# Two heads on 128 partitions for the score operands, mask rows cast by DMA: an attention and experts block on 8 cores

## The chip, the cores and the metric
One Trainium2 chip, 8 NeuronCores, one program on all of them. Each core computes half of the rows of one of four sequences (blocks of 64 rows, alternating between the two cores of a pair) and shares nothing with the others while it runs. The metric is the device time of the slowest core, in microseconds. A core has the engines PE (TensorE), DVE (VectorE), ACT (ScalarE), POOL (GpSimd) and SP (SyncE, which only issues DMAs here).

## The reference
x is (4, 1024, 128) in float32. Two residual layers, with 16 heads of 8 columns:

```python
def _L0_attn_ref(x, Wq, bq, Wk, bk, Wv, bv, Wo, bo):        # on layernorm(x)
    q = feature_map((x @ Wq + bq).reshape(b, s, H, HD))      # exp(-y*y/2)
    k = feature_map((x @ Wk + bk).reshape(b, s, H, HD))
    v = (x @ Wv + bv).reshape(b, s, H, HD)
    coeff = jnp.sum(q * k, axis=-1, keepdims=True)
    return (coeff * v).reshape(b, s, H * HD) @ Wo + bo
...
# second layer, on layernorm(x): x = x + attention(layernorm(x, ln1)); x = x + moe_ff(layernorm(x, ln2))
scores = jnp.einsum('bqhd,bkhd->bhqk', q, k)                 # causal, t = 1024
scores = jnp.where(mask, -jnp.inf, scores)
attn = jax.nn.softmax(scores / np.sqrt(HEAD_DIM), axis=-1)
ctx = jnp.einsum('bhqk,bkhd->bqhd', attn, v).reshape(b, t, EMB)
...
h = jax.nn.silu(jnp.einsum('td,edh->eth', xf, w1)) * jnp.einsum('td,edh->eth', xf, w2)   # 8 experts, top 2, hidden 256
out = jnp.einsum('etd,te->td', jnp.einsum('eth,ehd->etd', h, w3), weight)
```

## The kernel before, in words
Four stages follow each other.

**Front (L1021 to L1082 on PE, stages of every engine run skewed by L416).** The 1024 rows go through in four chunks of 256. Per chunk: moments and norm_x on DVE (rsqrt on POOL, L505), a turn, three projections (L1035 to L1039), two squares and an identity on ACT (L928 to L933), square_sum (L654, DVE), an exponential, coeff (L1045), mix, mix_out, make_x1 (L668), the second norm (norm_x1, L695), a turn, and heads (L1065), which gives keys, queries and values. The lists `ACT_STAGES` and `DVE_STAGES` (L51, L53) set each engine's order; `clear` on ACT and `cast_hidden` on DVE are stages in them.

**Score operands.** Scores must be exact to about f32 with bf16 matmuls. So q and k are each split in three bf16 parts (part1 on ACT L951, rests on DVE L703, part2 on ACT L961, part3 on POOL L526) and six products of parts are stacked along the contraction: `kop` and `qop` hold for each of 16 heads 6 x 8 = 48 rows, then 8 mask rows (48 to 55), zeros to row 95 and 2 rows (96, 97) for the row maximum, of which `kop` holds -1. All of rows 0 to 95 are cleared first: `kop` by ACT (L908, eight pieces), `qop` by DVE (L625) and POOL (L511). The mask rows arrive in f32 (L432), are cast by DVE (L705 to L708) and spread over the heads by four DMAs on SP's queue (L449 to L453), which wait for all the clears and the cast (L445 to L448). Behind them in the same queue come the 24 loads of the parts (`load`, L440, called by `rows_of_half`, L455): per half of the sequence and part, each waits for the parts of that half only.

**Maxima and exponentials.** Queries are in two halves, heads in four groups of four (a context is a group and a half; `CONTEXTS`, L62). For each context a max unit (PE L1089 and L1095; DVE L715) computes scores with rows 0 to 95 into one of four ring banks and a DVE instruction reduces them to row maxima: 96 units, 64 of 512 columns and 32 of 256. The maxima are split in two bf16 parts, turned (L1098), copied by DVE (L753) and moved by one small DMA into rows 96 and 97 of `qop` (L461). Then exp units (PE L1115, ACT L974) compute the scores again, transposed, with 98 rows, so that the maximum is already subtracted, into one of three banks, and ACT takes the exponential. `EXPS` (L71) puts as many heads in a unit as fit in a bank of 512 columns: 80 units. POOL zeroes the diagonal blocks (select, L587) and PE multiplies by v on four column groups of 32 (pv, L1134), with a ones column for the sum. `vop`, v's operand, is cleared by POOL (L530).

**Experts (up L1184, down L1205).** Products in three f32r terms; starts when all exponentials are done (L1194).

The order of the work of the last two stages is written out ahead by a planner in Python, `work_order()` (L97). It keeps a clock for every engine with assumed durations (L194 to L268), takes at each step the unit that can start first, with small preferences (`MARGIN`, `LATER`), and every engine runs its share of that one list in order. `LATE_HALF` (L91) is the earliest planned time for maxima of the second half of the queries.

## Time and profile before

| | us |
|---|---|
| median of 3 runs, slowest core | 180.67 (179.99 to 189.35) |
| profiled execution, span of the slowest core (5) | 179.4 |
| spans of the other cores | 173.8 to 177.7 |
| busy on core 5: PE, DVE, ACT, POOL | 144.8, 121.7, 85.4, 58.9 |

The profiled execution's own device time is not listed apart from its span. Starts and durations in rows are microseconds from the span's start on core 5. PEclk is the granted TensorE clock, 1.00 for 2.4 GHz and 0.50 for 1.2 GHz. A DMA's row in SP's queue is its issue, not its flight; "x3" in such a row merges neighbours.

### The profile page before, as it was taken

How to read it: one execution, taken by the hardware profiler on the slowest of the kernel's cores; microseconds unless marked ns; L12 is line 12 of the kernel's file. 1: busy time of each engine (PE TensorE's matmuls, PEld its weight loads, DVE VectorE, ACT ScalarE, POOL GpSimd, SP SyncE). 2: the span in 40 equal slices, each digit the busy share in tenths (PEclk: the TensorE clock that was granted, in tenths of full speed). 3: DMA queues.
4: the chain of work that ended last, by engine and by line, in shares of the span. 5: the costliest groups of instructions: out<-in, count | busy, mean ns of one | idle time of the engine just before them, and what ended most of it. 6: DMA issues, size and time to landing. Idle time of an engine off the chain costs nothing.

```text
span 179.4 us, 3505 instructions; the slowest of 8 cores (173.8 to 179.4 us)
## 1 busy us (share of the span) xinstructions
PE 144.8 (81%) x1152; PEld 93.2 (52%) x1152; DVE 121.7 (68%) x444; ACT 85.4 (48%) x180; POOL 58.9 (33%) x106
## 2 busy tenths in 40 slices
PE   6633968645007869997999899999999999999993
PEld 2223846424002224443444444445446999999992
DVE  6937478761007977899788999970537687778663
ACT  8443667446500014554186376669787423333330
POOL 4663055579990007478004402210404010010000
PEclk9997599995555555798589999999999999999999
DMA  5489400434555510000500000000000000010001
GB/s 96 91 272 348 176 2 0 47 58 91 105 101 106 103 25 3 1 4 0 108 13 2 1 5 0 1 5 1 5 0 0 4 0 4 0 29 5 0 0 29
DMA packets 7430, 8.26 MB, mean 46 GB/s; under 512 B 963, under 2 KB 6595, under 8 KB 7029
## 3 DMA queue, kind: packets, MB, share of 16 engines
q1 hardware_dynamic: 7413, 8.05, 19.4%
q8 instruction: 9, 0.15, 0.3%
q14 instruction: 8, 0.07, 0.1%
HBM read 4.41 MB, written 0.26 MB: 26 GB/s over the span
## 4 chain that ended last, share of the span: by engine, by line
PE 60%; DMA 11%; issue 10%; DVE 9%; SPq 3%; ACT 3%; POOL 2%; DVEq 0%; ACTq 0%
PE ps L1201 13%; PE ps L1143 10%; PE ps L1095 10%; PE ps L1128 9%; PE ps L1216 8%; DMA kop<-kp 4%; DMA hidden_in<-hidden_rows 4%; DVE probs L695 2%; DMA qop<-maxrows 2%; POOL rr L507 2%; PE ps L1112 2%; SPq L443 1%; DVE unread L723 1%; PE ps L1053 1%; ACT probs L981 1%
## 5 line engine op out<-in xcount | busy, mean ns | idle before, releaser
L723 DVE CUSTOM_DVE_ANT_0 unread<-ps,hidden 128x512 bf16<-128x512 f32 (+1 forms) x96 | 52.9, 592 | 16.6 <-PE ps L1095 16.5
L981 ACT ACTIVATE probs<-ps 128x512 f32<-128x512 f32 (+1 forms) x80 | 40.7, 558 | 41.8 <-PE ps L1128 41.2
L1095 PE MATMUL ps<-kop,qop 96*128 96x512 bf16 (+1 forms) x96 | 34.3, 422 | 12.9 <-DMA kop<-kp 11.6
L591 POOL TENSOR_SCALAR_AFFINE_SELECT probs<-probs 64x256 f32<-64x256 f32 x32 | 13.1, 409 | 58.4 <-ACT probs L981 58.4
L1128 PE MATMUL ps<-qop,kop 98*128 98x256 bf16 (+3 forms) x192 | 27.4, 260 | 1.2 <-DMA qop<-maxrows 1.2
L1143 PE MATMUL ps<-probs,vop 128*32 128x256 f32 (+3 forms) x384 | 27.0, 355 | 0.4 <-ACT ctxT L990 0.4
L1095 PEld LDWEIGHTS ps<-kop,qop 96*128 96x128 bf16 x96 | 9.0, 105 | 28.8 <-issue 13.8
L1005 ACT ACTIVATE kp<-ps 128x256 f32<-128x256 f32 x32 | 12.3, 384 | 23.8 <-PE ps L1201 23.7
L1128 PEld LDWEIGHTS ps<-qop,kop 98*128 98x128 bf16 x192 | 16.3, 104 | 12.9 <-issue 5.7
L1201 PE MATMUL ps<-h_head,w_head 128*128 128x256 f32 x64 | 19.5, 304 | 0.0
L878 DVE TENSOR_TENSOR kr<-ps,kp 128x256 f32<-128x256 f32 x32 | 13.4, 423 | 8.4 <-ACT kp L1005 8.0
L1201 PE MATMUL ps<-h_head,w_rest 128*128 128x256 f32 x64 | 18.0, 281 | 0.0
L1201 PE MATMUL ps<-h_rest,w_head 128*128 128x256 f32 x64 | 18.0, 281 | 0.0
L1216 PE MATMUL ps<-w_s,kr 128*128 128x128 f32 x128 | 17.1, 276 | 0.0
L1216 PEld LDWEIGHTS ps<-w_s,kr 128*128 128x128 f32 x128 | 15.6, 191 | 0.2 <-DVE kr L878 0.2
L1143 PEld LDWEIGHTS ps<-probs,vop 128*32 128x32 f32 x384 | 7.8, 111 | 10.5 <-issue 6.8
L1201 PEld LDWEIGHTS ps<-h_head,w_head 128*128 128x128 f32 x64 | 12.1, 189 | 0.3 <-issue 0.2
L1201 PEld LDWEIGHTS ps<-h_rest,w_head 128*128 128x128 f32 x64 | 12.1, 189 | 0.0
L1201 PEld LDWEIGHTS ps<-h_head,w_rest 128*128 128x128 f32 x64 | 12.1, 189 | 0.0
L584 POOL TENSOR_TENSOR w_rest<-w_s,w_head 128x256 fp32r<-128x256 f32 x16 | 11.6, 722 | 0.0
L890 DVE SCALAR_TENSOR_TENSOR xo<-ps,wc,xo 128x128 f32<-128x128 f32 x32 | 9.7, 346 | 2.0 <-PE ps L1216 1.6
L1045 PE MATMUL ps<-probs,headones 128*128 128x256 f32 x8 | 3.7, 561 | 6.0 <-ACT probs L939 5.8
(127 smaller groups left out, 199.7 us busy)
## 6 DMA issues: line engine op xcount, KB each, us to landing
w_s<-w SPq DMA_DIRECT2D x3, 1024.0 KB, 13.0
kop<-kp SPq DMA_DIRECT2D x12, 128.0 KB
qop<-qp SPq DMA_DIRECT2D x12, 64.0 KB
xs<-x SPq DMA_DIRECT2D x4, 128.0 KB, 3.6
mats_s<-mats SPq DMA_DIRECT2D x2, 256.0 KB, 6.4
kop<-hidden_bf SPq DMA_DIRECT2D x1, 256.0 KB
yo<-y SPq DMA_DIRECT2D x2, 128.0 KB, 2.5
xo<-xy SPq DMA_DIRECT2D x2, 128.0 KB, 3.4
```

The lines of the kernel that those rows point to most:

```text
L584: g_.tensor_tensor(w_rest[n][:, e, :].bitcast(F32R), w_s[n][:, e, :], w_head[n][:, e, :], ALU.subtract).then_inc(sem("w_rest_done"), 1)
L591: g_.affine_select(out=d, in_=d, compare_op=ALU.is_ge, fill=0.0, base=0, pattern=[[0, HG], [1, BLOCK]], channel_multiplier=-1).then_inc(se ...
L723: v.tensor_tensor_reduce(out=unread[n % 2][:, 0:end - at], in0=ring_buf[ring_at[MAX_UNITS[n]]][:, 0:end - at], in1=hidden[:, SEQ - W * (t ...
L878: v.tensor_tensor(hid[m % 2][:, k, :], up_b[u % UP_RING], silu[u % UP_RING], ALU.mult)\
L890: v.scalar_tensor_tensor(xo[:, t, :], down_b[m % 2][:, i * P:(i + 1) * P], wc[:, t, e:e + 1], xo[:, t, :], ALU.mult, ALU.add).then_inc(sem ...
L981: a.activation(probs[n % NB][:, i:i + heads, 0:w], exp_buf[u % EXP_RING][:, 0:heads * w].rearrange("p (i q) -> p i q", i=heads), ACT.Exp, ...
L1005: a.activation(silu[u % UP_RING], gate_b[u % UP_RING], ACT.Silu).then_inc(sem("silu_done"), 1)
L1095: t_.matmul(ring_buf[n][:, 0:end - at], qop[t // TH][0:MAX_ROW, h, t % TH * P:(t % TH + 1) * P], kop[0:MAX_ROW, h, at:end], start=True, st ...
L1128: last = t_.matmul(exp_buf[u % EXP_RING][:, k * w:(k + 1) * w], kop[0:ROWS, h, j * P:(j + 1) * P], qop[HALF_OF[c]][0:ROWS, h, lo % HALF:lo ...
L1143: last = t_.matmul(pvb[32 * i:32 * (i + 1), lo:hi], vop[:, j, g * HG + i, :], probs[n % NB][:, i, 0:hi - lo], start=j == 0, stop=n in LAST ...
L1201: last = t_.matmul((gate_b, up_b)[n][u % UP_RING], w[:, e, k * P:(k + 1) * P].bitcast(F32R), t[:, at].bitcast(F32R), start=i == 0, stop=i ...
L1216: last = t_.matmul(down_b[m % 2][:, t * P:(t + 1) * P], hid[m % 2][:, k, t * P:(t + 1) * P], w3_s[:, e, k, :], start=k == 0, stop=k == KH - 1)
```

## The change
- `kop` and `qop` hold 8 pairs of heads on 128 partitions: head 2i on partitions 0 to 63, head 2i+1 on 64 to 127. A side's 64 rows are 8 groups of 8, one group per column of a head: slots 0 to 5 the six products, slot 6 the mask row, slot 7 the maximum (two of the eight such rows are used in each side, the others are zero rows of the mask input). Nothing is left to clear, so the clears and their waits go.
- The mask rows come as 16 rows of 3 x 1024, and a DMA on POOL's queue, POOL's first instruction, loads and casts them. SP spreads them by six DMAs (16 partitions each), which wait only for that load.
- Each of the 24 loads of parts writes 16 partitions in steps of 8 (8 pairs) instead of 8 adjoining ones (16 heads). The columns of wq and wk are ordered for it on the host.
- Max units of a pair's two sides follow each other and use 64 rows each. An exp unit is one side of a tile: 2 heads; 96 units instead of 80. The contraction is 64 rows in both kinds.
- `vop` is cleared by ACT at its start; POOL's order changes (the `hidden` mask and `rank` come earlier).
- Planner: 96 exp units; the second side of a pair costs 0.03 to 0.05 us of PE; `LATE_HALF` 7 instead of 12; the last pv of a context waits until the context before is turned.

```diff
-MASK_ROW = len(PRODUCTS) * HD
-MAX_ROW = 96
-ROWS = MAX_ROW + 2
+SIDES = 2
+HH = HEADS // SIDES
+SIDE_ROWS = P // SIDES
+STEP = SIDE_ROWS // HD
+MASK_SLOT = len(PRODUCTS)
+MAX_SLOT = MASK_SLOT + 1
+MAX_STEP = SIDE_ROWS // 2
+HH_GROUP = 4 // SIDES
...
-MAX_UNITS = [("max", g, t, i, at) for g, lo, hi in CONTEXTS for t in range(lo // P, hi // P)
-             for i in range(HG) for at in range(0, W * (t + 1), BANK)]
+MAX_UNITS = [("max", g, t, pair * SIDES + side, at) for g, lo, hi in CONTEXTS for t in range(lo // P, hi // P)
+             for pair in range(HH_GROUP) for at in range(0, W * (t + 1), BANK) for side in range(SIDES)]
...
-LATE_HALF = 12.0
+LATE_HALF = 7.0
...
-            if j or c <= len(ctx_out):
+            if (j or c <= len(ctx_out)) and (n not in LAST_TILE or c <= turned_ctx):
...
-            pe = start + heads * (0.003 + w / 2400)
-            act = max(act, pe + hop, pv_done[n - NB] + hop if n >= NB else 0.0) + 0.055 + heads * w / 1200
+            pe = start + (0.05 if u[1] % SIDES else HH_GROUP * (0.01 + w / 2400))
+            act = max(act, pe + hop, pv_done[n - NB] + hop if n >= NB else 0.0) + 0.1 + HH_GROUP * w / 1200
...
-                pe, us = start + w / 2400 + 0.003, 0.07 + w / 960
+                pe, us = start + (w / 2400 if u[3] % SIDES == 0 else 0.03), 0.08 + w / 960
...
-        kop = sb("kop", [P, HEADS, SEQ], BF16)
-        qop = [sb(f"qop{h}", [P, HEADS, HALF], BF16) for h in range(2)]
+        kop = sb("kop", [P, HH, SEQ], BF16)
+        qop = [sb(f"qop{h}", [P, HH, HALF], BF16) for h in range(2)]
...
-                            sp.dma_start(op[row * HD:(row + 1) * HD], parts[:, part, columns]).then_inc(loaded, 16)
-
-                sp.wait_ge(sem("kop_cleared"), 2 * NG)
-                sp.wait_ge(sem("qop_cleared"), NG)
-
-                sp.wait_ge(sem("hidden_rows_cast"), 1)
-                for op, row, first, n, at, width in (
-                        (kop, MASK_ROW, 0, NT, 0, SEQ), (qop[0], MASK_ROW, NT, NT, 0, HALF),
-                        (qop[1], MASK_ROW, NT, NT, HALF, HALF), (kop, MAX_ROW, 2 * NT, 2, 0, SEQ)):
-                    sp.dma_start(op[row:row + n, :, :], hidden_bf[first:first + n, at:at + width].unsqueeze(1)
-                                 .to_broadcast([n, HEADS, width])).then_inc(sem("hidden_placed"), 16)
+                            sp.dma_start(op[row::STEP], parts[:, part, columns]).then_inc(loaded, 16)
+
+                sp.wait_ge(sem("hidden_rows_loaded"), 16)
+                for slot in range(2):
+                    for op, at, width in ((kop, slot * SEQ, SEQ), (qop[0], 2 * SEQ + slot * OWN, HALF),
+                                          (qop[1], 2 * SEQ + slot * OWN + HALF, HALF)):
+                        sp.dma_start(op[MASK_SLOT + slot::STEP, :, :], hidden_bf[:, at:at + width].unsqueeze(1)
+                                     .to_broadcast([SIDES * HD, HH, width])).then_inc(sem("hidden_placed"), 16)
...
+                g_.dma_start(hidden_bf[:, :], hidden_rows).then_inc(sem("hidden_rows_loaded"), 16)
...
-                def clear_queries(g):
...
-                for g in range(2):
-                    some = slice(g * HEADS // 2, (g + 1) * HEADS // 2)
-                    v.memset(qop[0][0:MAX_ROW, some, :].bitcast(F32), 0.0).then_inc(sem("qop_cleared"), 1)
-
...
-                def cast_hidden(c):
-                    if c == 2:
-                        dve.wait_ge(sem("hidden_rows_loaded"), 16)
-                        v.tensor_copy(hidden_bf[:, :], hidden_in[:, :]).then_inc(sem("hidden_rows_cast"), 1)
...
-                for n in range(2 * NG - NC):
-                    clear_keys(n)
+                act.wait_ge(sem("consts_ready"), 1)
+                a.mul(vop[:, :, :, :].rearrange("p t h c -> p (t h c)"), power[:, 0:1].to_broadcast([P, NT * HEADS * 32]),
+                      0.0).then_inc(sem("vop_cleared"), 1)
...
-                    t_.matmul(ring_buf[n][:, 0:end - at], qop[t // TH][0:MAX_ROW, h, t % TH * P:(t % TH + 1) * P],
-                              kop[0:MAX_ROW, h, at:end], start=True, stop=True).then_inc(sem("ring_ready"), 1)
+                    t_.matmul(ring_buf[n][:, 0:end - at], qop[t // TH][rows, hh, t % TH * P:(t % TH + 1) * P],
+                              kop[rows, hh, at:end], start=True, stop=True).then_inc(sem("ring_ready"), 1)
...
-                    for k in range(heads_):
-                        h = g * HG + i + k
+                    rows = slice(side * SIDE_ROWS, (side + 1) * SIDE_ROWS)
+                    for pair in range(HH_GROUP):
+                        hh = g * HH_GROUP + pair
```

## Rows read from the trace of the kernel before
**Rows 1.** Windows: us; busy (x) of PE, PEld, DVE, ACT, POOL; PEclk, DMA share, GB/s.
```profile
9.00:16.00 7.00, 1.75 (x8) 1.34 (x8) 4.03 (x3) 2.27 (x5) 4.24 (x3) 0.97 0.92 304
16.00:22.00 6.00, 5.68 (x16) 4.61 (x17) 2.12 (x8) 3.79 (x9) 0.00 (x0) 0.50 0.65 240
43.00:54.50 11.50, 0.00 (x0) 0.00 (x1) 0.30 (x2) 4.43 (x5) 10.47 (x8) 0.50 0.58 103
54.50:74.00 19.50, 17.32 (x70) 6.21 (x70) 16.40 (x69) 3.24 (x7) 4.33 (x8) 0.51 0.28 51
74.00:119.00 45.00, 43.10 (x425) 20.58 (x425) 41.56 (x156) 24.93 (x53) 16.35 (x32) 0.92 0.07 14
137.00:179.40 42.40, 39.52 (x345) 38.91 (x342) 29.17 (x103) 14.12 (x36) 1.89 (x4) 1.00 0.03 8
```

**Rows 2.** Chain that ended last, the front: start us, us, what.
```profile
4.54 7.41 DMA hidden_in<-hidden_rows
...
18.39 0.85 PE ps L1036 x2
...
46.41 7.99 DMA kop<-kp
```

**Rows 3.** Order of time, front: start, us, engine, line, what [idle before].
```profile
2.10 3.90 ACT L912 ACTIVATE kop<-power 96x1024 f32<-96x1024 f32 x4
...
10.62 0.47 ACT L929 ACTIVATE probs<-ps,cols 128x256 f32<-128x256 f32 x1
...
11.44 3.51 POOL L530 MEMSET vop<- 128x4096 f32 x1
11.97 3.52 DVE L708 CAST hidden_bf<-hidden_in 18x1024 bf16<-18x1024 f32 x1 [3.20 <-DMA hidden_in<-hidden_rows]
15.42 0.40 DVE L654 TENSOR_TENSOR probs<-probs 128x256 f32<-128x256 f32 x1
...
23.25 1.92 DVE L695 TENSOR_SCALAR probs<-xs,st,rr 128x128 f32<-128x128 f32 x2 [0.75 <-POOL rr L507]
...
33.80 1.00 DVE L695 TENSOR_SCALAR probs<-xs,st,rr 128x128 f32<-128x128 f32 x2 [0.68 <-POOL rr L507]
...
35.93 0.42 DVE L668 TENSOR_TENSOR xs<-ps,xs 128x256 f32<-128x256 f32 x1 [0.27 <-PE ps L1053]
```

**Rows 4.** Order of time: SyncE's queue, and ACT at 33.36.
```profile
31.08 4.90 SPq L452 DMA_DIRECT2D qop<-hidden_bf  x2
...
37.46 3.65 SPq L443 DMA_DIRECT2D qop<-qp  x3
...
44.44 1.27 SPq L443 DMA_DIRECT2D kop<-kp  x2
...
33.36 0.27 ACT L951 CAST qp<-ps 128x128 bf16<-128x128 f32 x1
```

**Rows 5.** Costliest groups: busy, mean ns of one, idle before and releaser.
```profile
L723 DVE CUSTOM_DVE_ANT_0 unread<-ps,hidden 128x512 bf16<-128x512 f32 (+1 forms) x96 | 52.9, 592 | 16.6 <-PE ps L1095 16.5
```

**Rows 6.** Order of time, last chunk's first parts and first maxima.
```profile
42.37 0.27 ACT L951 CAST qp<-ps 128x128 bf16<-128x128 f32 x1
...
54.53 3.15 PE L1095 MATMUL ps<-kop,qop 96*128 96x256 bf16 x9 [11.61 <-DMA kop<-kp]
```

**Rows 7.** Chain that ended last, in the maxima stage.
```profile
61.90 3.67 DMA qop<-maxrows
...
92.18 0.57 PE ps L1143 x8
```

**Rows 8.** Order of time, from the last maximum to the last exponential.
```profile
118.26 0.69 DVE L723 CUSTOM_DVE_ANT_0 unread<-ps,hidden 128x512 bf16<-128x512 f32 x1
...
119.96 0.21 DVE L756 COPY maxrows<-ps 16x128 bf16<-16x128 bf16 x1
...
127.82 2.07 ACT L981 ACTIVATE probs<-ps 128x512 f32<-128x512 f32 x4 [0.40 <-PE ps L1128]
...
136.17 0.38 ACT L981 ACTIVATE probs<-ps 128x256 f32<-128x256 f32 x1 [0.20 <-PE ps L1128]
```

More of the change, by code:

```diff
@@ L44 @@
 PRODUCTS = ((0, 0), (0, 1), (0, 2), (1, 0), (1, 1), (2, 0))
[L45 to L47 removed]
+SIDES = 2
[6 more added lines that the diff above has]
+HH_GROUP = 4 // SIDES
 PE_STAGES = (("coeff", 1), ("project", 0), ("heads", 3), ("turn2", 2), ("mix_out", 1), ("turn", -1))
[L51 removed]
+ACT_STAGES = (("turned", 0), ("squares", 0), ("part1", 3), ("scale_shift", 2), ("exponential", 0),
               ("part2", 3))
[L53 removed]
+DVE_STAGES = (("norm_x", -2), ("moments_x", -4), ("mix", 1), ("square_sum", 0), ("rests", 3),
               ("make_x1", 1), ("stats_x1", 1), ("moments_x1", 1), ("var_x1", 1), ("norm_x1", 1))
@@ L69 @@
 TILES = [(c, j, max(lo, j * BLOCK), hi) for c, (_, lo, hi) in enumerate(CONTEXTS) for j in range(hi // BLOCK)]
-EXPS = [(n, i, heads) for n, (_, _, lo, hi) in enumerate(TILES)
-        for heads in [max(k for k in (1, 2, 4) if k * (hi - lo) <= BANK)] for i in range(0, HG, heads)]
-EXPS_UNTIL = [sum(1 for u in EXPS if u[0] <= n) for n in range(len(TILES))]
 CAUSAL = [lo == j * BLOCK for _, j, lo, _ in TILES]
@@ L527, in part3 @@
                             .then_inc(sem("part3_done"), 1)
+                pool.wait_ge(sem("vop_cleared"), 1)
+                g_.memset(vop[:, :, :, HD:HD + 1], 1.0).then_inc(sem("vop_cleared"), 1)
+                masks = sem("masks_ready")
+                g_.memset(hidden[:, :], 0.0).then_inc(masks, 1)
                 pool.wait_ge(sem("bo_loaded"), 16)
                 add_bias(0)
-                g_.memset(vop[:, :, :, :], 0.0).then_inc(sem("vop_cleared"), 1)
-                rsqrt(rr, ve2, 0, sem("ve2_done"), sem("rr_done"))
-                add_bias(1)
-                pool.wait_ge(sem("vop_cleared"), 1)
-                g_.memset(vop[:, :, :, HD:HD + 1], 1.0).then_inc(sem("vop_cleared"), 1)
-                clear_queries(2)
-                rsqrt(rr, ve2, 1, sem("ve2_done"), sem("rr_done"))
-                add_bias(2)
-                clear_queries(3)
-                part3(0)
-                rsqrt(rr, ve2, 2, sem("ve2_done"), sem("rr_done"))
-                add_bias(3)
-                part3(1)
-                rsqrt(rr, ve2, 3, sem("ve2_done"), sem("rr_done"))
-                masks = sem("masks_ready")
-                g_.memset(hidden[:, :], 0.0).then_inc(masks, 1)
                 pool.wait_ge(masks, 1)
-                last = SEQ - W
-                for at, first, step in ((last, 0, -1), (last + P, -BLOCK, -1), (last + P + BLOCK, -BLOCK, 0)):
+                end = SEQ - W
+                for at, first, step in ((end, 0, -1), (end + P, -BLOCK, -1), (end + P + BLOCK, -BLOCK, 0)):
                     part = hidden[:, at:at + BLOCK]
@@ L557, in _ @@
                 g_.memset(euler[:, :], math.e).then_inc(sem("rank_done"), 1)
+                rsqrt(rr, ve2, 0, sem("ve2_done"), sem("rr_done"))
+                add_bias(2)
+                rsqrt(rr, ve2, 1, sem("ve2_done"), sem("rr_done"))
+                add_bias(3)
+                part3(0)
+                rsqrt(rr, ve2, 2, sem("ve2_done"), sem("rr_done"))
+                part3(1)
+                rsqrt(rr, ve2, 3, sem("ve2_done"), sem("rr_done"))
+                part3(2)
                 pool.wait_ge(sem("ve1_done"), NC)
@@ L721, in max_unit @@
                         dve.wait_ge(sem("ring_used"), used_at[MAX_UNITS[n - 2]] + 1)
-                    to = rowmax[g][:, i, t:t + 1] if whole else first_max[:, g, i, t - TH:t - TH + 1]
+                    pair, side = divmod(i, SIDES)
+                    to = rowmax[g][:, side, pair, t:t + 1] if whole else first_max[:, g, side, pair, t - TH:t - TH + 1]
                     v.tensor_tensor_reduce(out=unread[n % 2][:, 0:end - at],
@@ L1089, in max_unit @@
                 def max_unit(g, t, i, at):
-                    n, end, h = ring_at["max", g, t, i, at], min(at + BANK, W * (t + 1)), g * HG + i
+                    n, end = ring_at["max", g, t, i, at], min(at + BANK, W * (t + 1))
+                    pair, side = divmod(i, SIDES)
+                    rows, hh = slice(side * SIDE_ROWS, (side + 1) * SIDE_ROWS), g * HH_GROUP + pair
                     ring_free(n)
@@ L1125, in exp_unit @@
                         pe.wait_ge(sem("exp_done"), u - EXP_RING + 1)
-                    for k in range(heads_):
-                        h = g * HG + i + k
-                        last = t_.matmul(exp_buf[u % EXP_RING][:, k * w:(k + 1) * w],
-                                         kop[0:ROWS, h, j * P:(j + 1) * P],
-                                         qop[HALF_OF[c]][0:ROWS, h, lo % HALF:lo % HALF + w],
+                    rows = slice(side * SIDE_ROWS, (side + 1) * SIDE_ROWS)
+                    for pair in range(HH_GROUP):
+                        hh = g * HH_GROUP + pair
+                        last = t_.matmul(exp_buf[u % EXP_RING][:, pair * w:(pair + 1) * w],
+                                         kop[rows, hh, j * P:(j + 1) * P],
+                                         qop[HALF_OF[c]][rows, hh, lo % HALF:lo % HALF + w],
                                          start=True, stop=True)
```

100 lines of the change are left out of this document (43 added, 57 removed).

## The prediction, made before the change was timed
> **What bounds the kernel now.** I read the stretches first. The span of 179.4 us falls into four parts [rows 1]: a front that mixes the sequence and makes q, k and v, which ends with 11.5 us in which TensorE does nothing (43.0 to 54.5, DVE 0.3 us); the maxima stage, 54.5 to 119, in which DVE is busy 16.40 + 41.56 = 58.0 us of 64.5; a tail of exponentials, 119 to 137; and the experts, 137 to 179.4, TensorE busy 39.5 of 42.4. So different things bound it.
> Next the chain and the order of time in the front. The chain goes early through the load of the mask rows (issued at 4.54, 7.41 us), and late through the last key load of the first half, issued at 46.41, which lands 7.99 us later [rows 2]. DVE's program holds square_sum(0) behind the mask rows' cast: ACT's second square of chunk 0 ends at 11.09, square_sum(0) runs at 15.42, after a wait for the load and a cast of 3.52 us, beside GpSimd's clear of vop (from 11.44, 3.51 us) [rows 3].
> Third, SyncE's queue: two mask broadcasts take 4.90 us to issue and the q and k loads only start at 37.46, though the first half's first parts are in bf16 at 33.6 (ACT, 33.36); later loads go out every 0.63 us [rows 4]. So the start of the maxima is set by clears, then mask rows, then loads, one behind the other in SyncE's queue.
> Last the maxima stage: DVE's 96 reductions are busy 52.9 us and wait 16.5 us for TensorE [rows 5], 11.5 of that before the first one; 5 us are left for all the later waits. DVE is the bound there.
>
> **The change, part by part.** The sum is made against the profiled execution (span 179.4). Its own time is not given apart; the median of the runs, 180.67, is 1.3 above the span, and I add that at the end.
>
> *1. The cast on DVE, the clears.* Without the cast, square_sum(0) can run at 11.2 instead of 15.42: 4.2 us. TensorE had a long pause there and its granted clock was 0.50 (1.2 GHz) at 16 to 22 [rows 1]; a projection of 256 columns then took 0.85 us [rows 2]. With a pause of 1.2 us I expect 2.4 GHz, and the five steps of that stretch, some 4.6 us, shrink by half; part of it is covered by DVE's order (square_sum(1) runs ahead of make_x1(0)), so 1.9 us. norm_x1(0), at 23.25, thus comes at 17.1. It takes 1.92 us for its two instructions, beside GpSimd's add_bias and clear of qop, and 1.00 at 33.80 with no clear behind it [rows 3]. The two steps from 23.25 to 33.80 lose some 0.8 us each, so norm_x1(2) comes at 26.1 and make_x1(3), at 35.93, at 28.3: 7.6 us earlier. ACT clears vop (4096 elements) at the start, instead of kop, 4 times 1024 in 3.90 us [rows 3]: the same, over by 6, when ACT has nothing else; its squares come at 10.6. Were it twice as long, it would delay them by less than 1 us. GpSimd gets its short jobs (hidden, rank) earlier, between its waits: 0. The GpSimd DMA that casts the mask rows does not occur in the trace. From below 0, since nothing asks for it before SyncE has issued w3 at 9.5; from above the plain load's 7.41 us [rows 2], doubled, which ends by 16, still ahead of where SyncE's queue lets the broadcasts land. I take 0.
>
> *2. The mask rows' broadcasts.* Six instead of four, 768 KB instead of 448, they move from 30.2 to about 10, behind the expert weights. These are in at about 20 (304 GB/s at 9 to 16 [rows 1]), so the broadcasts land at 26 to 30. What follows them in SyncE's queue is the loads, due from 33.6 - 7.6 = 26.0, so a slowness of the broadcasts would be paid in full. I take 0 and keep 4 us for the range.
>
> *3. The q and k loads, 24 as before with the same bytes.* Slow bound: 103 GB/s as at 43 to 54.5 [rows 1], so that the first half's 12 loads (1.18 MB) take 11.5 us and the last is in at 26.0 + 1 + 11.5 + 3 = 41.5. Fast bound: SyncE's issue, 0.63 us each [rows 4]: 6 loads of part 1 from 26.0 to 29.8, 4 of part 2 to 32.4, 2 of part 3 to 33.7, and 3 us to land: 36.7. I take 37.0, near the fast one, since the share of the DMA engines was 0.58 at 103 GB/s and 0.92 at 304 GB/s [rows 1]: they carry three times the load stage's rate when the destination has many partitions, and each load now writes 16 spread ones instead of 8 adjoining ones.
> The Trainium skill (DMA: Bandwidth & Descriptors, the section on why a DMA increments its semaphore by 16) says that a transfer runs on the largest number of engines up to 16 that divides both slowest dimensions: 8 for [8, ...], 16 for [16, ...]. By it the rate would about double, which gives the fast bound again; the trace's 0.58 at 103 GB/s agrees with about half the engines in use.
> The arithmetic is done earlier: the last chunk's first parts were in bf16 at 42.65 (ACT, 42.37 [rows 6]), and come at about 34, with the better clock of the front. So the maxima begin at 37.0 instead of 54.53 [rows 6]: 17.5 us. The second half's 12 loads are issued from 34 to 43 and in by 46. The first 24 reductions, all of the first half, last until 48, so nothing waits for them.
>
> *4. Scores as two halves of the array.* Streaming columns at 2.4 GHz: maxima 64 x 512 + 32 x 256 = 40960, 17.1 us; scores 36864, 15.4 us. If the two sides run together, up to half of 32.5 us leaves TensorE. It is not the bound, so what counts is what DVE still waits for: of 64.5 us 58.0 are busy [rows 1]. Bounds: a stage of 58.0 (no wait) and of 64.5 (as now). I take 60, nearer to the first: TensorE gets at least 8 us of room, more than the waits. DVE's own work is unchanged. The maxima end at 97.0 instead of 118.95 (118.26 + 0.69 [rows 8]).
>
> *5. The tail.* After the last reduction the row copy ends 1.2 us later (119.96 + 0.21 [rows 8]) and its DMA takes 3.67 [rows 7]: 4.9 us. Before, context 7's 14 exponentials started only 8.9 us after the last reduction (127.82), behind a late context 6; they took 8.7 us (until 136.55) [rows 8]. With TensorE freed and ACT idle 20 of 45 us at 74 to 119 [rows 1], I expect context 6 to be over in time. Sixteen exponentials instead of 14 cost 0.3 more. Tail: 4.9 + 9.0 = 13.9 instead of 17.6 (the upper bound). Last exponential at 110.9, experts from 111.4.
>
> *6. The experts* keep their 42.4 us [rows 1]. What is late next is the first half's hidden state: its chain of small steps waits for the last maximum; before, it had the 18 us of the tail, now 14.4. If it needs them all, that gives back 3.6.
>
> Sum: 111.4 + 42.4 = 153.8 of span, plus 1.3: **155 us**, 25.6 us less: 17.5 ahead of the maxima, 4.5 in their stage, 3.7 in the tail.
>
> **The rivals.**
> *A. The loads are no faster.* For it: 103 GB/s with SyncE issuing back to back; against it the share of 0.58. The maxima start at 41.5, or 45 with slow broadcasts: 160 to 163.
> *B. The sides run one after the other.* The trace of before has no row tiles. Against it: probs by v, four heads on four column groups, takes 0.57 us for 4 x 256 columns of f32 [rows 7], where one projection of 256 such columns, 0.85 at half clock, would take 0.43 at full. Then TensorE has today's work, the stage keeps 64.5 and the tail 17.6: 155 + 4.5 + 3.7 = 163.
> The Trainium skill (TensorE: Matmul & The Clock Gate, Part 3, on packing small matmuls) says that matmuls on different row groups run at the same time, each starting about 4 ns after the other; by that a pair costs one, and B would not occur. No run here shows it yet.
> *C. TensorE's clock stays low.* It had 0.51 at 54.5 to 74, with DVE busy 84% [rows 1], and has less to do now. The whole stage at 84% would be 69 us instead of 60; probs by v at twice 0.57 in the tail adds up to 3: 167.
> *D. Slower than before.* B and C together, throughout: at 1.2 GHz, one after the other, maxima 34.1 us, scores 30.7, probs by v 48 steps of 1.14 down to 0.4, some 38, turns 7: 110 us of TensorE from 37.0 on, which makes it the bound; experts from 148, in all 148 + 42.4 + 1.3 = 192. It decides once TensorE's work from 37.0 to the last exponential exceeds 104 us. Against it: a granted clock of 0.92 at 74 to 119.
> *E. The maxima's start does not move*, tied to something that I don't see: 155 + 17.5 = 173. All the waits of the front have their rows, so I give it little.
>
> **How the numbers follow.** Forecast 0.50 (its own range 150 to 160); A 0.15; B 0.14; C 0.11; D 0.03; E 0.04; and 0.03 for better than 150. The time is the forecast's, 155. The range takes in A and B: 149 to 165 leaves out C, D and E. About 2% (3.6 us) can be told from no change: faster 0.96, same 0.01, slower 0.03 (D).
>
> **What would show it.** square_sum(0) near 11.2; no granted clock of 0.5 at 16 to 22; the first q load near 26 and a load stage above 140 GB/s; the first maximum near 37 (41 or later is A); the 96 reductions over in 58 to 61 us; the two sides' matmuls starting together (if not, B); the granted clock of the maxima stage (0.5 is C); the last exponential 14 us after the last reduction; experts 42.4 us. The prediction is wrong if the first maximum starts after 45 or the reductions take over 66 us.

## The result: slower by 3%, and the profile after

| | before | after |
|---|---|---|
| median of 4 executions, slowest core (us) | 180.76 (179.99 to 189.35) | 186.07 (185.08 to 186.46) |
| ratio | | 1.031, 95% interval 1.027 to 1.035 |
| profiled execution: span of the slowest core | 179.4 | 184.7 (core 1; others 177.1 to 182.3) |

The forecast was 155 us, range 149 to 165, and 0.96 on faster. It was wrong. In some executions of any kernel the cores of one die are granted a lower clock and end later: ratios compare executions without that, for `x3`, `x7` and `x11`, where at least half are such, the times without it are named, and the profiled execution of `x5` is one of them. All rows of after are of core 1. The stretches first (columns as in [rows 1], bounds set by this trace):

```profile
16.00:22.00 6.00, 4.41 (x25) 3.20 (x23) 3.70 (x13) 4.00 (x11) 1.40 (x2) 1.00 0.90 267
22.00:36.00 14.00, 10.32 (x53) 8.38 (x54) 8.91 (x36) 7.27 (x23) 6.25 (x11) 0.93 0.49 108
36.00:43.00 7.00, 4.29 (x16) 1.44 (x14) 4.50 (x19) 5.01 (x7) 6.84 (x7) 0.50 0.52 132
43.00:54.50 11.50, 7.78 (x30) 2.45 (x30) 11.50 (x39) 2.15 (x5) 5.15 (x4) 0.50 0.15 40
54.50:74.00 19.50, 18.87 (x151) 6.59 (x149) 16.80 (x53) 7.56 (x22) 12.19 (x23) 0.50 0.01 2
74.00:98.00 24.00, 20.94 (x57) 5.28 (x56) 24.00 (x101) 2.07 (x4) 0.00 (x0) 0.50 0.12 23
98.00:119.00 21.00, 19.93 (x191) 6.25 (x191) 6.12 (x24) 12.88 (x30) 5.63 (x12) 0.74 0.01 1
119.00:142.00 23.00, 21.30 (x270) 8.96 (x270) 4.36 (x18) 18.42 (x45) 6.00 (x14) 1.00 0.01 2
142.00:184.70 42.70, 39.72 (x342) 39.02 (x339) 29.97 (x114) 14.58 (x36) 2.09 (x3) 0.99 0.03 8
```

At 43 to 54.5, where nothing ran before, DVE is now busy throughout: the maxima started early, as forecast. The row to stop at is 74 to 98: DVE is busy 24.00 of 24 us, and ACT 2.07. Before, ACT was busy 24.93 of 45 us at 74 to 119. So the exponentials stood still while the maxima ran on alone. The order of time of the front and the loads (columns as in [rows 3]) shows that the steps ahead of that came 1.6 to 2.4 us behind their forecast times:

```profile
3.12 2.41 SPq L428 DMA_DIRECT2D cols<-vectors  x1
...
13.58 0.42 DVE L639 TENSOR_TENSOR probs<-probs 128x256 f32<-128x256 f32 x1 [3.60 <-ACT probs L904]
...
28.36 1.83 SPq L441 DMA_DIRECT2D qop<-qp  x3
...
30.36 0.42 DVE L653 TENSOR_TENSOR xs<-ps,xs 128x256 f32<-128x256 f32 x1 [0.28 <-PE ps L1026]
...
38.57 0.61 PE L1070 MATMUL ps<-kop,qop 64*128 64x256 bf16 x4 [1.71 <-DMA kop<-kp]
```

square_sum(0) is at 13.58 instead of 15.42 (forecast 11.2), make_x1(3) at 30.36 instead of 35.93 [rows 3] (forecast 28.3), the first load at 28.36 instead of 37.46 [rows 4] (forecast 26.0), the first maximum's matmul at 38.57 instead of 54.53 [rows 6] (forecast 37.0).

Then the order of time on ACT, from the middle of the maxima to the last exponential (every L954 is a group of exponentials, L963 the copy of a context's output):

```profile
70.63 0.45 ACT L954 ACTIVATE probs<-ps 128x128 f32<-128x128 f32 x2 [1.20 <-PE ps L1104]
78.09 2.07 ACT L954 ACTIVATE probs<-ps 128x512 f32<-128x512 f32 x4 [7.01 <-PE ps L1104]
101.54 0.37 ACT L963 COPY ctxT<-ps 128x256 f32<-128x256 f32 x1 [21.39 <-PE ps L1119]
102.11 1.08 ACT L954 ACTIVATE probs<-ps 128x512 f32<-128x512 f32 x2 [0.19 <-PE ps L1104]
...
140.63 0.45 ACT L954 ACTIVATE probs<-ps 128x128 f32<-128x128 f32 x2
```

From 80.16 to 101.54, 21.4 us, ACT does nothing. It waits for a copy whose matmuls (probs by v, L1119) come at 101. The last of the 96 reductions starts at 101.51. The costliest groups (busy, mean ns of one, idle before them and its releaser):

```profile
L954 ACT ACTIVATE probs<-ps 128x512 f32<-128x512 f32 (+3 forms) x96 | 41.1, 498 | 35.2 <-PE ps L1104 34.9
L705 DVE CUSTOM_DVE_ANT_0 unread<-ps,hidden 128x512 bf16<-128x512 f32 (+1 forms) x96 | 52.0, 588 | 3.9 <-PE ps L1070 3.9
```

The reductions wait only 3.9 us for TensorE (16.5 before [rows 5]): from the first to the last of them it is 63.1 us, 39.12 to 102.19, of which DVE is busy 60.4. But the exponentials' own windows (busy and count of L954 alone, clock, DMA share, GB/s) show 68 of 96 behind it:

```profile
52.00:72.00 20.00, 9.32 (x24) 0.50 0.01 2
72.00:101.50 29.50, 2.07 (x4) 0.50 0.10 19
101.50:142.00 40.50, 29.76 (x68) 0.91 0.01 2
```

Before, 28 of 80 ran after 119. So the tail, from the end of the last reduction to the last exponential, is 102.2 to 141.1, 39 us, instead of 17.6. What came earlier, 16.0 us ahead of the first reduction and 0.8 in the stage from it, is paid back by 21.3 us more of tail and 1.1 between it and the experts.

**Why the work has this order.** Nothing in the hardware makes ACT wait: each engine runs its share of the planner's list, and that is how the list reads. M is a max unit (M17 is 17 of them in a row), e an exp unit, P a pv, T the turn of a context's maxima and C the turn of its output. The stretch around T3, from the function in the kernel:

```
before  T3 P C1 P M3 P M3 e C2 e M e M e2 ... (M, e and P in turn) ... last M; 29 of 80 e left
after   T3 M8 e3 M e M7 T4 M7 T5 M17 T6 M9 C1 P e2 C2 P e2 ...               68 of 96 e left
```

Context 1's output turn (C1) has its input ready when T3 is placed, yet it stands behind all the maxima. Two lines make that. The key, `max(ready + MARGIN, pe) + LATER`, takes the unit that can start first; a max has margin 0, a turn_ctx 0.3. Both want a ring bank, and both get the same bank-free time. As long as `pe`, the planned time of TensorE, lies beyond that time by the margin, the margin drops out and the turn is preferred. The change prices the second side of a pair at 0.03 or 0.05 us of PE, so the planned PE now runs ahead of the planned DVE, `pe` never lies that far beyond the bank-free time again, and the margin makes the max win every time until none is left. The other line is new: `n not in LAST_TILE or c <= turned_ctx` holds the last pv of context 2 until C1 is placed. Behind that pv the three exponential buffers (NB) fill, and no exponential can follow. Each line alone is small. That they act together can be had from the function in the kernel, without a chip: the kernel before with the new rule alone plans the very order that it had (29 of 80 left), after without the rule leaves 28 of 96, after with full prices 34, and only both together leave 68. The runs below test what that order costs.

### The profile page after: what moved, and what is told of

Read it like the earlier page. It is cut to its first block, busy times and chain, and to the rows that moved or that the text cites. A ratio compares the mean times of both kernels' runs of the same rounds, so it can differ in the third digit from the quotient of the medians.

```text
span 184.7 us, 3554 instructions; the slowest of 8 cores (177.1 to 184.7 us)
## 1 busy us (share of the span) xinstructions
PE 158.6 (86%) x1152; PEld 87.6 (47%) x1152; DVE 116.7 (63%) x441; ACT 81.2 (44%) x189; POOL 54.5 (30%) x104
## 4 chain that ended last, share of the span: by engine, by line
PE 52%; issue 18%; DVE 10%; ACT 7%; DMA 5%; SPq 5%; POOL 1%; DVEq 0%; ACTq 0%
PE ps L1177 11%; PE ps L1119 11%; PE ps L1192 8%; PE ps L1104 7%; PE ps L1070 7%; DMA cols<-vectors 4%; SPq L441 3%; DVE unread L705 3%; PE ps L1087 2%; ACT probs L954 2%; DVE maxparts L729 2%; DMA kop<-kp 2%; DVE rowmax L705 1%; PE ps L1018 1%; PE ps L1008 1%
## 5 line engine op out<-in xcount | busy, mean ns | idle before, releaser
L954 ACT ACTIVATE probs<-ps 128x512 f32<-128x512 f32 (+3 forms) x96 | 41.1, 498 | 35.2 <-PE ps L1104 34.9
L705 DVE CUSTOM_DVE_ANT_0 unread<-ps,hidden 128x512 bf16<-128x512 f32 (+1 forms) x96 | 52.0, 588 | 3.9 <-PE ps L1070 3.9
L1070 PE MATMUL ps<-kop,qop 64*128 64x512 bf16 (+1 forms) x96 | 41.1, 536 | 7.7 <-DVE rowmax L705 3.5
L580 POOL TENSOR_SCALAR_AFFINE_SELECT probs<-probs 64x256 f32<-64x256 f32 x32 | 13.2, 411 | 69.2 <-ACT probs L954 69.2
L1119 PE MATMUL ps<-probs,vop 128*32 128x256 f32 (+3 forms) x384 | 30.8, 400 | 0.6 <-POOL probs L580 0.4
L1104 PE MATMUL ps<-qop,kop 64*128 64x256 bf16 (+3 forms) x192 | 27.8, 290 | 0.6 <-ACT probs L954 0.3
L1070 PEld LDWEIGHTS ps<-kop,qop 64*128 64x128 bf16 x96 | 9.3, 104 | 35.0 <-DVE rowmax L705 18.1
L1104 PEld LDWEIGHTS ps<-qop,kop 64*128 64x128 bf16 x192 | 10.3, 103 | 19.0 <-ACT probs L954 10.3
L747 DVE RECIPROCAL recip<-ps 128x8 f32<-128x8 f32 x8 | 1.6, 206 | 19.5 <-PE ps L1087 19.4
L1119 PEld LDWEIGHTS ps<-probs,vop 128*32 128x32 f32 x384 | 8.5, 118 | 10.9 <-issue 6.4
L963 ACT COPY ctxT<-ps 128x256 f32<-128x256 f32 x8 | 3.1, 392 | 22.6 <-PE ps L1119 22.6
## 6 DMA issues: line engine op xcount, KB each, us to landing
kop<-hidden_bf SPq DMA_DIRECT2D x2, 256.0 KB, 12.3
```

Of the source, the lines that this page charges most:

```text
L580: g_.affine_select(out=d, in_=d, compare_op=ALU.is_ge, fill=0.0, base=0, pattern=[[0, HG], [1, BLOCK]], channel_multiplier=-1).then_inc(se ...
L705: v.tensor_tensor_reduce(out=unread[n % 2][:, 0:end - at], in0=ring_buf[ring_at[MAX_UNITS[n]]][:, 0:end - at], in1=hidden[:, SEQ - W * (t ...
L954: a.activation(probs[n % NB][:, side * HH_GROUP:(side + 1) * HH_GROUP, 0:w], exp_buf[u % EXP_RING][:, 0:HH_GROUP * w].rearrange("p (i q) - ...
L1070: t_.matmul(ring_buf[n][:, 0:end - at], qop[t // TH][rows, hh, t % TH * P:(t % TH + 1) * P], kop[rows, hh, at:end], start=True, stop=True) ...
L1104: last = t_.matmul(exp_buf[u % EXP_RING][:, pair * w:(pair + 1) * w], kop[rows, hh, j * P:(j + 1) * P], qop[HALF_OF[c]][rows, hh, lo % HAL ...
L1119: last = t_.matmul(pvb[32 * i:32 * (i + 1), lo:hi], vop[:, j, g * HG + i, :], probs[n % NB][:, i % SIDES * HH_GROUP + i // SIDES, 0:hi - l ...
```

## The experiments

The first four kernels ran on one chip, with the kernel before at 181.53 us; the next four on another (179.81); the last three again on another (179.76). Ratios are to the kernel before on the same chip, with their 95% intervals.

**1. One margin.** `x1` is after with the turn of a context as eager as a max:

```diff
-MARGIN = {"pv": 0.3, "turn_max": 0.3, "turn_ctx": 0.3, ...
+MARGIN = {"pv": 0.3, "turn_max": 0.3, "turn_ctx": 0.0, ...
```

> The changed kernel with one planner constant changed: MARGIN of turn_ctx 0.0 instead of 0.3, so that the turn of a finished context is no longer put behind every maximum. Theory 'starved turn' (the new rule for the last pv of a context waits for a turn that the planner postpones until the maxima run out, so 68 of 96 exponential units come after the last reduction): exponentials run beside the maxima again, the last exponential comes 14 to 18 us after the last reduction instead of 40, the whole 155 to 163 us. Rival 'low clock' (row tiles keep TensorE at 1.2 GHz, and that is what stretches the middle): the order is mended but the time stays at 172 us or more. Rival 'operands' (64-row matmuls or their DMAs cost it): no change, 186.

Measured: 166.33 us (166.11 to 166.82), ratio 0.919 (0.911 to 0.927). No instruction is added or taken away, and 20 us go against after (ratio 0.919 against 1.031). It is 3.3 us above the 155 to 163 expected, and 6 below the 172 of the rival 'low clock'. Exponentials behind the last maximum in the list: 28 of 96. In the trace of its slowest core (5) the last reduction ends at 105.70, and the last exponentials are these, 14.2 us later (forecast 13.9); the experts' function table follows at 121.41:

```profile
119.47 0.45 ACT L954 ACTIVATE probs<-ps 128x128 f32<-128x128 f32 x2
...
121.41 1.28 ACT L978 ACT_TABLE_LOAD   x1
```

**2. The planner's costs.** `x2` is after with the second sides at full price in the plan alone:

```diff
-            pe = start + (0.05 if u[1] % SIDES else HH_GROUP * (0.01 + w / 2400))
+            pe = start + HH_GROUP * (0.01 + w / 2400)
-                pe, us = start + (w / 2400 if u[3] % SIDES == 0 else 0.03), 0.08 + w / 960
+                pe, us = start + w / 2400, 0.08 + w / 960
```

> The changed kernel with the planner's PE costs for the second side of a pair set back to full ones (no 0.03 and 0.05 us), nothing else. Theory 'starved turn': with a slower PE in the plan the turn is no longer behind a maximum in every comparison, the starvation goes, and the time comes within 3% of x1 (157 to 166 us). If the cause is the rule alone, whatever the costs, it stays at 186; low clock: 172 or more.

Measured: 172.78 us (171.52 to 173.76), ratio 0.954 (0.943 to 0.965). With `turn_ctx` still at 0.3 and the new rule in place, C1 comes in the list with only two units between T3 and it. So the cheap second side is needed to starve the turn, and either undoing, of the price or of the margin, is enough. In its trace (core 7) the reductions run from 40.4 to 109.1 and the last exponential starts at 126.7: a stage of 68.7 us and a tail of 18, where after has 39. The time is above the 157 to 166 expected and just inside what the rival 'low clock' allowed (172 or more); what speaks against the rival is the tail. The 6.4 us over `x1` are a longer tail (34 of 96 left instead of 28) and a longer stage, in which the casts of L729 take 7.5 us in place of 2.9, beside GpSimd's work (section 7).

**3. The same order, in the kernel before.** `x3` is before with the new rule, and the output turns of context 1 and later allowed only when no max is left:

```diff
-            ready.append((max(place(u)[0], ctx_out[turned_ctx]), u))
+            if turned_ctx < 1 or not maxima:
+                ready.append((max(place(u)[0], ctx_out[turned_ctx]), u))
-            if j or c <= len(ctx_out):
+            if (j or c <= len(ctx_out)) and (n not in LAST_TILE or c <= turned_ctx):
```

> The kernel before (old operands, clears, cast) with the new rule for the last pv and with the turns of contexts 1 and later allowed only when the maxima are used up: the order of the changed kernel put on the old one. Theory 'starved turn': the exponentials move behind the maxima, 20 to 28 us more than before, 201 to 209 us. If the order were not the cost (low clock or operands), within 8 us of before.

Measured: 197.88 and 198.54 us against 181.53 (204.34 in the median of all 4). That is 17 us over before, 3 us short of the lower end expected. So the order is bad in itself, and does not need the new operands. On its slowest core (6) the tail is 38.3 us, as long as in after, where before had 17.6; the stage is 56.0 us where before had 63.9, and the first reduction is at 59.0 instead of 55.1. Together these are the 17. The waits of that core (engine, line, releaser: us in total, times, longest) have the same single long one:

```profile
POOL probs L592 <- ACT probs L982: 72.8, 21, 33.0
ACT ctxT L991 <- PE ps L1144: 22.4, 1, 22.4
```

After has 69.2 with a longest of 34.8, and 22.6 with a longest of 21.4, in these places. No run takes the rule alone out of after. By the planned order ACT and TensorE would then wait for each other: the copy of context 2 on ACT waits for C1, which stands on TensorE behind matmuls that wait for later exponentials of ACT.

**4. `LATE_HALF`.** `x4` is after with `LATE_HALF = 12.0` again, one execution.

> The changed kernel with LATE_HALF back at 12. Starved turn: the order of the turns is the same, so 184 to 188 us, the constant costs nothing. If the early start of the late maxima were the cost: 175 or less.

Measured: 184.78 us, that of after within 1%, as expected, and 68 of 96 are left in its list too. The constant has no part that this run shows.

**5. The margin in the kernel before, and further down in after.** `x7` is before with `turn_ctx` 0.0, `x8` after with -0.3.

> The kernel before with the one planner constant of x1 (MARGIN of turn_ctx 0.0 instead of 0.3). Starved turn: before, the planner's PE was slow enough for turns to get in, so the constant does little there, within 2% of before. If the constant alone were worth what x1 gained (19 us), 162 us.

> The changed kernel with MARGIN of turn_ctx at -0.3. Starved turn: any value that lets the turns in will do, within 2% of x1 (163 to 169 us).

Measured: `x7` 183.23 us, one execution (186.46 in the median of all 4), against 179.81, so no gain, rather 2% lost; its list leaves 29 of 80, as before. `x8` 168.31, ratio 0.940 (0.932 to 0.949), with 27 of 96 left. Both are as expected. The value 0.0 is no general improvement. It pays in after because the turn was starved there, and earlier is not better still.

**6. The clock of the maxima.** With the order mended, 166.3 is left against 155. The stage of the maxima had a granted clock of 0.50 where the forecast had counted on little waiting. Windows of `x1`, its slowest core:

```profile
40.00:54.00 14.00, 9.77 (x33) 2.65 (x30) 13.82 (x51) 2.21 (x4) 7.64 (x4) 0.50 0.29 75
54.00:66.00 12.00, 11.74 (x92) 4.42 (x93) 10.13 (x34) 5.36 (x16) 8.38 (x16) 0.50 0.01 3
```

and core 7 of the same execution, which ended first (span 159.7, against 162.2 to 164.6 of the others):

```profile
core 7 of [0, 1, 2, 3, 4, 5, 6, 7], span 159.7 us
...
54.00:66.00 12.00, 11.11 (x139) 4.78 (x137) 11.74 (x43) 7.38 (x22) 10.54 (x21) 0.97 0.01 3
```

At 1.2 GHz TensorE is busy 11.74 of 12 us and DVE has 10.13; at 0.97 DVE has 11.74. Up to 54 DVE is full at 0.50 (13.82 of 14 us), so 1.2 GHz costs nothing on this core while little but maxima runs. It costs when the exponentials join them: from its first to its last reduction core 7 takes 61.5 us, this core 65.5. Two kernels give TensorE more to do: `x5` is `x1` with 16 matmuls of 512 columns, whose result nothing reads, between the last projection and the first maximum; `x6` is `x1` with every max matmul issued twice into the same bank.

> x1 (turn of a context first) with 16 matmuls of 512 columns into an idle bank between the last projection and the first maximum, where TensorE otherwise waits for the loads. Theory 'clock' (what x1 still lacks against the forecast, some 6 us in the maxima stage, comes from a granted clock of 0.5 from 40 to 66 us): the first maxima run at 2.4 GHz; if the clock then stays up, the maxima stage takes 60 to 63 us instead of 66 and the whole 160 to 164; if it falls again within a few us because the maxima alone keep TensorE too idle, 165 to 168. Rival 'DVE bound' (the waits come from the order, not the clock): clock up but the time unchanged.

> x1 with every matmul of a maximum issued twice into the same bank (the same result, twice TensorE's work there, 17 us more of streaming at 2.4 GHz). Theory 'clock': with more to do TensorE is granted 2.4 GHz earlier, and the stage is no longer than x1's, 162 to 167 us. Rival 'TensorE work': the clock doesn't change and the extra work is paid at 1.2 GHz, 172 to 185 us.

Measured: `x5` 166.66 us, ratio 0.931 (0.924 to 0.939); `x6` 169.26, ratio 0.941 (0.931 to 0.951). In `x5` the clock was up in the gap (0.67 to 1.00 at 36 to 40) and down again to 0.50 or 0.52 at 54 to 66 on five cores, and the time is in the 165 to 168 expected for that; the three with 0.86 to 0.98 there ended first, with spans of 157.4 to 160.0 against 161.3 to 164.1. In `x6` it was 0.88 to 1.00 at 54 to 66 on all eight, where `x1` has 0.50 on six, 0.70 and 0.97; the time lies between the 162 to 167 and the 172 to 185 that were expected of the two theories. On its core 1:

```profile
40.00:54.00 14.00, 12.04 (x58) 3.76 (x56) 13.26 (x45) 2.62 (x6) 6.79 (x7) 0.50 0.15 39
54.00:66.00 12.00, 11.89 (x153) 5.17 (x145) 10.25 (x38) 7.02 (x20) 9.47 (x19) 0.99 0.01 2
```

The 17 us more of streaming cost 3 to 4 us of time, with the higher clock in that part of the stage. What it gave it took again: DVE has 10.25 of 12, as at 0.50 without the copies. So the clock is worth some 4 us on a core (core 7 of `x1` against the others), but neither kernel got it for all eight at a profit.

**7. Two small terms.** In `x1` on core 5, DVE's small operations on the maxima (L729, L733) take 0.15 to 0.17 us in most places, and more where a tensor operation of GpSimd is already running. In order of time, the first two, with GpSimd's residual steps:

```profile
43.13 2.33 POOL L564 TENSOR_TENSOR y<-y,fbo_r 64x1024 f32<-64x1024 f32 x1
44.35 1.14 DVE L729 CAST maxparts<-rowmax 128x8 bf16<-128x8 f32 x1
45.54 2.33 POOL L564 TENSOR_TENSOR xy<-xs,y 64x1024 f32<-64x1024 f32 x1
45.75 2.15 DVE L733 TENSOR_TENSOR maxparts<-rowmax,maxparts 128x8 bf16<-128x8 f32 x1
```

Each of DVE's two ends when GpSimd's instruction ends (45.49 and 45.46; 47.90 and 47.87). Before the change those four residual steps ran at 45 to 53.7, in DVE's dead time; the earlier start brought the maxima beside them. And in after SyncE's issue of the column load took 2.41 us where it took 0.43 before, with a DMA of GpSimd's in flight that is new. `x9` moves GpSimd's casting DMA from its first to its eighth instruction, `x10` moves the residual behind the twelfth select (and SyncE's wait for it one context later), `x11` does both; all start from `x1`.

```diff
 # x9, x11
-                g_.dma_start(hidden_bf[:, :], hidden_rows).then_inc(sem("hidden_rows_loaded"), 16)
                 g_.memset(power[:, :], -0.5).then_inc(consts, 1)
...
                 g_.tensor_copy(identb[:, :], ident[:, :]).then_inc(consts, 1)
+                g_.dma_start(hidden_bf[:, :], hidden_rows).then_inc(sem("hidden_rows_loaded"), 16)
 # x10, x11
...
-                for step in range(4):
-                    residual(step)
...
                                 rest_of_weights(CAUSAL_UNTIL[n] - 1)
+                            if CAUSAL_UNTIL[n] == 12:
...
+                                for step in range(4):
+                                    residual(step)
...
-                    if c == NG - 1:
+                    if c == NG:
                         sp.wait_ge(sem("residual_done"), 4)
```

> The kernel with the context's turn first (166.33 us), and in it GpSimd issues its casting DMA of the mask rows as its eighth instruction, after the copy of the identity (near 4.0 us), instead of as its first (1.3 us). On five of its eight cores, the issue of the column load in SyncE's queue, at 3.12 us, took 1.5 to 2.9 us, on the others 0.43. If GpSimd's DMA in flight is what holds it, the load's issue takes 0.43 on all eight, the columns are in near 7.5, square_sum(0) comes 2 us earlier (near 11.5), and so do the first maximum (37.6) and the end: 164.3 us. If the hold comes from elsewhere (the loads of x), or another issue takes it over, it stays at 166.3.

> The kernel with the context's turn first (166.33 us), and in it GpSimd's four residual instructions (1.89, 1.89, 2.33 and 2.33 us) run after its twelfth select, near 72, in a gap of 12 us, instead of at 39.2 to 47.9, beside the first maxima; SyncE's wait for them moves behind one more context. Before the change they lay at 45.0 to 53.7, ahead of the maxima. On the slowest core DVE's small operations on the maxima take 1.14 us at 44.35 and 2.15 us at 45.75, the second ending with GpSimd's instruction, where the same ones take 0.16 beside nothing. If GpSimd's tensor operations hold them, both go down to some 0.2, the maxima end 2.9 us earlier and the kernel takes 163.4 us; part may come back at 72 to 80, where one such pair lies beside the moved instructions (2 us, 165.4). If the small operations are long for another reason, 166.3.

> Both edits of the two runs before: the casting DMA as GpSimd's eighth instruction, and the residual after the twelfth select. The two places are apart, so the gains add: 2.0 + 2.9 = 4.9 us, 161.4 us, or as much as the two runs alone show together. If it is less than their sum, both pay into one wait, that of the maxima for TensorE at a granted clock of 0.50.

Measured: `x9` 167.82 us, ratio 0.933 (0.928 to 0.939); `x10` 164.57, ratio 0.918 (0.910 to 0.925); `x11` 165.62, one execution (166.96 in the median of all 4). `x10` is within the 163.4 to 165.4 expected. `x9` missed its 164.3 and is not even at the rival's 166.3, and `x11` missed its 161.4: there is no gain of `x9` to add.

In `x9` the issue takes 0.43 us on all eight cores, as expected of GpSimd's DMA in flight, and it does not help. The chain of its slowest core still has the column load for 8.16 us, from the same start:

```profile
3.12 8.16 DMA cols<-vectors
11.30 0.38 ACT probs L897
```

ACT's first use of the columns is at 9.8 to 11.6 on its cores and square_sum(0) at 12.3 to 15.1, later than in `x10` on the same chip (8.8 to 9.7, and 11.3 to 12.8), which keeps the DMA first. A short issue only let the 1 MB weight loads go out 2.4 us earlier (5.01 instead of 7.42), beside columns that had not landed. That these take its bandwidth is likely; no run here takes them away.

In `x10` the first two small operations are down (its core 2, the slowest):

```profile
42.66 0.17 DVE L729 CAST maxparts<-rowmax 128x8 bf16<-128x8 f32 x1
43.08 0.16 DVE L733 TENSOR_TENSOR maxparts<-rowmax,maxparts 128x8 bf16<-128x8 f32 x1
```

So the hold is GpSimd's, and 3 us of DVE time come back at that place. Two later ones, at 51.1 and 52.6 beside GpSimd's splitting of the expert weights, still take 0.92 and 1.24. The Trainium skill (SBUF — State Buffer, "Who interferes with whom") says that a DVE instruction in a 2-port mode, which a cast can enter, contends with GpSimd, that whoever issues first keeps the shared ports for the whole instruction, and that a DVE instruction with two inputs in SBUF contends with a GpSimd instruction that reads SBUF. The trace agrees: the cast and the two-input operation are held to the end, and the reductions, which read PSUM and one tile in SBUF, keep their 0.69 us beside the same instructions. As a whole `x10` can't be told from `x1` across chips (0.918 and 0.919); against `x9`, on the same chip, it is clearly ahead. It is 15 us under the kernel before on its chip. Yet most of its cores did gain: over four executions the median span of a core is 158.1 us in `x10` and 162.7 in `x1` (176.2 and 176.8 before, on their chips). The metric is the slowest core, and in the profiled execution that is core 2, 161.6 us, whose granted clock at 54 to 66 was 0.60, where the other seven had 0.79 to 1.00. In `x1` six cores had 0.50 there. So the gain of the other cores is the end of the hold and a higher clock together, and no run here separates them.

## Why the prediction was wrong, step by step

The failed step is number 5, the tail: it was put at 13.9 us and measured 38.9. Of the 30.9 us by which the span of 184.7 exceeds the 153.8 of the sum, 25.0 are in it; 2.1 lie ahead of the first reduction, 3.1 in the stage, and 1.1 between tail and experts, which take 0.4 less.

The table sets the forecast against three cores (us). Its last column is picked, as the core that comes nearest the forecast: one of two such among the eight of `x10`, a kernel with two more edits, whose slowest core takes 161.6. It shows that the sum can be reached with a mended order and a high clock, and no more; that its rows agree within 1.3 us is partly luck.

| | forecast | after, core 1 | `x1`, core 5 | `x10`, core 1 |
|---|---|---|---|---|
| first reduction (forecast: first maximum) | 37.0 | 39.1 | 40.2 | 37.2 |
| stage of the maxima | 60 | 63.1 | 65.5 | 58.7 |
| tail | 13.9 | 38.9 | 14.2 | 14.2 |
| experts begin | 111.4 | 142.7 | 121.4 | 111.6 |
| span | 153.8 | 184.7 | 164.6 | 154.7 |

The rows behind the last column, in order of time: the first max matmul, the last reduction, the last exponentials (that core's clock was 1.00 at 54 to 66; the other seven had 0.60 to 1.00 and spans of 154.6 to 161.6).

```profile
36.60 0.61 PE L1070 MATMUL ps<-kop,qop 64*128 64x256 bf16 x4 [1.37 <-DMA kop<-kp]
...
95.18 0.69 DVE L705 CUSTOM_DVE_ANT_0 unread<-ps,hidden 128x512 bf16<-128x512 f32 x1
...
109.64 0.45 ACT L954 ACTIVATE probs<-ps 128x128 f32<-128x128 f32 x2
```

*Step 1, the front.* Right in the main: the cast gone, the clock 1.00 at 16 to 22, norm_x1 in 1.00 instead of 1.92 us. make_x1(3) came 5.6 us earlier instead of 7.6. The 2 us were lost ahead of square_sum(0). On this core the column load landed at 10.08, where the trace of before has it by 8.60, and I took its landing as given. Behind it the projections of chunk 0 ran at a granted clock of 0.58 at 9.5 to 13.5 (0.96 before), which cost another microsecond. From the chain of after:

```profile
3.12 6.96 DMA cols<-vectors
...
10.62 1.19 PE ps L1008 x2
11.81 0.87 PE ps L1009 x2
```

"I take 0" for GpSimd's DMA held for its landing (issued at 1.30, landed 5.5 us later), but not for SyncE's issue beside it, 2.41 us instead of 0.43.

*Step 2, the broadcasts.* Right: issued from 10.15 to 14.4, landed some 12.5 us later, by 27, before the first load was issued. They cost nothing.

*Step 3, the loads.* Right. The first was issued at 28.36 and the 12 of the first half went out every 0.62 us, until 35.26; the last landed 3.18 us later, where before it took 7.99 [rows 2]. At 30 to 36 the rate was 159 GB/s with a DMA share of 0.62, above the 140 that I had named as the mark; 98 KB on the mean every 0.62 us are just that, so SyncE's issue is the bound, as the fast bound had it. Rival A is out. The Trainium skill (DMA: Bandwidth & Descriptors, "Why a DMA increments its semaphore by 16 and not by 1") takes the largest number of engines up to 16 that divides both slowest dimensions; an estimate from it was that the rate about doubles. The trace shows 1.5 times (159 against 103 GB/s), and can't show more since the issue comes first.

*Step 4, the stage.* The 60 us were mis-sized. In after it is 63.1: DVE is busy 60.4 and idle 2.7. On the slowest core of `x1` the stage is 65.5 (windows of 40.2 to 105.7, and below them its groups):

```profile
40.20:105.70 65.50, 57.85 (x521) 21.74 (x519) 61.09 (x226) 32.26 (x77) 28.00 (x44) 0.73 0.11 26
```

```profile
L733 DVE TENSOR_TENSOR maxparts<-rowmax,maxparts 128x8 bf16<-128x8 f32 x8 | 4.6, 581 | 0.0
L729 DVE CAST maxparts<-rowmax 128x8 bf16<-128x8 f32 x8 | 3.0, 379 | 0.0
...
L718 DVE TENSOR_TENSOR rowmax<-rowmax,first_max 128x8 f32<-128x8 f32 x4 | 2.0, 506 | 0.0
```

DVE is idle for 4.4 us in place of 2, as TensorE at 1.2 GHz doesn't keep up once exponentials join (DVE 10.13 of 12 us at 54 to 66), and busy for 61.1 in place of 58.0. The 3.1 are in its small operations: 9.6 us in the three groups shown (counted over the whole span), 6.6 before. These are what the earlier start did to a neighbour: I had looked at what GpSimd's work hid, and not at what it would now lie beside. "DVE's own work is unchanged" failed. Rival C was half right: the clock did stay low until 66 us, at a price of some 4 us and not of 9 plus 3, and `x1`'s 166.3 so near to its 167 is luck.

*Step 5, the tail: the step that failed.* "With TensorE freed and ACT idle 20 of 45 us ..., I expect context 6 to be over in time." That took for granted that what can run beside the maxima does. Whether it does is decided in the planner, whose costs and one rule are three of the change's lines; they stand in the list of the change, and I gave them no term, no price and no rival. Their price is 20 us (`x1`), more than the whole gain of the front. Freed TensorE time was not neutral for the plan either: it was the cheaper planned matmul that starved the turn (`x2`).

*Step 6, the experts.* 42.0 us in after and 43.2 in `x1` against 42.4: right.

*Rival B*, one side after the other throughout, is out: in places the two sides did run together. Four exp matmuls of 256 columns, two a side, in after, and four heads' before:

```profile
136.15 0.40 PE L1104 MATMUL ps<-qop,kop 64*128 64x256 bf16 x4
136.47 0.64 PE L1119 MATMUL ps<-probs,vop 128*32 128x256 f32 x8
```

```profile
128.23 0.63 PE L1128 MATMUL ps<-qop,kop 98*128 98x256 bf16 x4
128.79 0.32 PE L1143 MATMUL ps<-probs,vop 128*32 128x64 f32 x8
```

The next group starts 0.32 us after the first start, and 0.56 before; one after the other, 1024 columns at 2.4 GHz are 0.43. But the four at 137.05 take 0.55 again. So the sides gain in some places and not in others; what decides it, the runs don't show. *Rival D* had the sign and not the mechanism: the time did go up, TensorE wasn't the bound for it, and it got 0.03. *Rival E* is out.

## What to carry to other kernels

Where the order of work comes from a planner, a change of its assumed costs is a change of the program, whatever the hardware does: print the planned order before and after and count what is left behind the last unit of the bound stage. It needs no chip, and here 68 of 96 against 29 of 80 would have told. Run it with each of the new lines alone as well: here neither alone did it. A greedy key with a small margin is a hard priority as soon as the term that hid the margin becomes small. And when a stage moves earlier by 16 us, list what every engine does in the new place, since a neighbour that cost nothing may now hold the engine that is the bound.
